# A layer's out-projection, norm and MLP after the cross attention as a stream of their own, one body later

### What is the reference?

```python
x = _L0_xcond_ref(x, cond_1024, ctx_1024, ...)   # then _L1, _L2, _L3
# one layer (layer 3):
x_norm = _ln(x, norm1_w) * (1 + sc_msa) + sh_msa
self_out = _attn(q, k, v, attn_mask[None, None]).reshape(b, s, d) @ attn_out_W
x = x + g_msa * self_out
xc = _ln(x, normc_w) * (1 + sc_x) + sh_x
cross = _attn(qc, kc, vc, cond_kv_mask[:, None, None, :]).reshape(b, s, d) @ co_W
x = x + g_x * cross
xm = _ln(x, norm2_w) * (1 + sc_mlp) + sh_mlp
h = jax.nn.gelu(xm @ mlp_W1 + mlp_b1, approximate=True)
return x + g_mlp * (h @ mlp_W2 + mlp_b2)
# layer 1 differs: windows of 64 tokens; top_k(scores, 16) in the cross attention;
#   silu(u[..., :512]) * u[..., 512:] in the MLP.  Layer 2: gelu without the approximation.
```

### Which lines change?

The steps of R behind the cross attention (transposes of its output, out-projection, residual, norm, MLP) become a stream M. M of a pair runs one body later than its R, at positions 0 to 0.42, beside R and A of the next two pairs. R keeps its range 0 to 1 with fewer steps. H, whose pair in the next layer needs M's result of the same body, moves to 0.45 to 0.85, and there is one more body at the end. M has its own small tiles and a tile `gact` of its own; the room comes from loading layer 2's weights into layer 0's place once layer 0's last M is through. GpSimd scales the weights of the second projection and of the MLP late in R. The operations on the data are the same.

```diff
-W_AT, W_ALL = offsets(WIDTHS)
+W_SRC, _ = offsets(WIDTHS)
+
+W_AT, W_ALL = offsets([WIDTHS[0], WIDTHS[1], {}, WIDTHS[3]])
+W_AT[2] = offsets([WIDTHS[2]])[0][0]
...
+def out_proj_uses():
+    yield from ([("S", ("ot", t))] for t in range(TT))
+    yield [("S", ("onT",))]
+    yield [("S", ("pr",))]
+
+
 def r_uses(l, b):
 
-    def project_out(i):
-        yield from ([("S", ("ot", i, t))] for t in range(TT))
-        yield [("S", ("onT", i))]
-        yield [("S", ("pr", i))]
-
     yield [("S", ("gate",)), ("S", ("kv",))]
-    yield from project_out(0)
+    yield from out_proj_uses()
     yield []
-    yield [("S", ("nT", 1))]
+    yield [("S", ("nT",))]
     yield [("S", ("q",))]
     if l == 1:
         for i in range(G * TT + TAIL + 1):
@@ -145,9 +149,13 @@
         yield [("S", ("cT",))]
         for r in range(HG + 1):
             yield ([("P", ("cs", r, p)) for p in range(2)] if r < HG else []) + ([("S", ("co", r - 1))] if r else [])
-    yield from project_out(1)
+
+
+def m_uses(l, b):
+
+    yield from out_proj_uses()
     yield []
-    yield [("S", ("nT", 2))]
+    yield [("S", ("nT",))]
     yield from ([("P", ("m1", c))] for c in range(4 if l == 1 else 2))
     yield [("S", ("m2",))]
 
@@ -175,7 +183,7 @@
     yield [("S", ("v",))]
 
 
-USES = {"A": a_uses, "R": r_uses, "Y": y_uses, "H": h_uses}
+USES = {"M": m_uses, "R": r_uses, "A": a_uses, "Y": y_uses, "H": h_uses}
...
     if which == "R":
         return spread(n, 0.0, 1.0)
+    if which == "M":
+        return spread(n, 0.0, 0.42)
...
     if n == 0:
         return []
-    lo = 0.4 if others.get("Y", (0,))[0] == 1 else 0.1
-    return spread(n - 1, lo, lo + 0.4) + [0.9]
+    return spread(n - 1, 0.45, 0.85) + [0.9]
 
 
 def bodies():
 
-    for i in range(-3, len(SEQ)):
-        at = {"R": i, "A": i + 1, "Y": i + 2, "H": i + 3}
+    for i in range(-3, len(SEQ) + 1):
+        at = {"M": i - 1, "R": i, "A": i + 1, "Y": i + 2, "H": i + 3}
         yield {s: SEQ[n] for s, n in at.items() if 0 <= n < len(SEQ)}
 
 
 def order_of(body):
 
-    steps = [(at, "RAHY".index(s), s) for s, lb in body.items() for at in places(s, lb, body)]
+    steps = [(at, "MRAHY".index(s), s) for s, lb in body.items() for at in places(s, lb, body)]
     return [s for _, _, s in sorted(steps)]
...
+        gact = sb("gact", [P, 4 * N])
+        mstat = sb("mstat", [P, TT * 6])
+        mmv = sb("mmv", [P, TT * 2])
+        mveps = sb("mveps", [P, TT])
+        mrstd = sb("mrstd", [P, TT])
+        mrden = sb("mrden", [P, TT * H])
...
+        mon, moT = gact[:, 0:N], gact[:, 3 * N:4 * N]
...
-        gact = ptc
...
+            def weights_of_layer_2():
+                sp.wait_ge(*is_read("M", 0, B - 1, "m2"))
+                n, lo = sum(WIDTHS[2].values()), W_SRC[2]["mod"]
+                sp.dma_start(w[:, W_AT[2]["mod"]:W_AT[2]["mod"] + n], a["w"][:, lo:lo + n]).then_inc(loaded_w[2], 16)
+
             for body in bodies():
+                if body.get("R") == (1, 1):
+                    weights_of_layer_2()
...
+            def end(l, b):
+                yield from out_proj("M", l, b, 1, oec, ("R", l, b, "to" if l == 1 else "co", G - 1), wcproj[:, :],
+                                    "plain" if l == 1 else "rounds", mon, moT)
+                yield from norm_T("M", l, b, mz_ready, mon)
                 n_m1 = 4 if l == 1 else 2
                 for c in range(n_m1):
-                    key = ("R", l, b, "m1", c)
+                    key = ("M", l, b, "m1", c)
                     pair = take(*key)
                     for u in range(2):
                         chunk = c * C + u * HID if l == 1 else (2 * c + u) * C
-                        mm = pe.matmul(pair[:, u * N:(u + 1) * N], wcol(l, "m1", chunk), hT[:, :],
+                        mm = pe.matmul(pair[:, u * N:(u + 1) * N], wcol(l, "m1", chunk), moT,
                                        start=True, stop=True)
                     mm.then_inc(*filled(*key))
                     yield
                 for c in range(n_m1 - 2, n_m1):
-                    pe.wait_ge(*is_read("R", l, b, "m1", c))
+                    pe.wait_ge(*is_read("M", l, b, "m1", c))
                 pe.wait_ge(gated.sem, gated.value(l, b, 3))
-                key = ("R", l, b, "m2")
+                key = ("M", l, b, "m2")
                 bank = take(*key)
                 for t in range(TT):
                     for c in range(4):
@@ -933,7 +963,7 @@
                 mm.then_inc(*filled(*key))
                 yield
 
-            run({"R": rest, "A": attention, "Y": ahead, "H": head}, second_prologue)
+            run({"M": end, "R": rest, "A": attention, "Y": ahead, "H": head}, second_prologue)
...
                             g = j // TT
+                            if g == 0:
+                                act.wait_ge(*is_full("M", *before(l, b), "ot", TT - 1))
                             copy(oec[:, g * N:(g + 1) * N], ("R", l, b, "to", g))
...
+                        if r == 1 and before(l, b):
+                            act.wait_ge(*is_full("M", *before(l, b), "ot", TT - 1))
                         if r > 0:
                             copy(oec[:, (r - 1) * N:r * N], ("R", l, b, "co", r - 1))
...
+                def weights_of_the_end():
+                    if before(l, b):
+                        pool.wait_ge(*is_read("M", *before(l, b), "m2"))
+                    weights(1)
+                    weights(2)
+                    pool.wait_ge(gated.sem, gated.value(l, b, 2))
+                    pool.wait_ge(z_ready.sem, z_ready.value(l, b, 4))
+                    add_bias(l, b, 1, xbias)
+
+                pool.wait_ge(*is_read("R", l, b, "gate"))
+                weights(0)
+                pool.wait_ge(gated.sem, gated.value(l, b, 1))
+                pool.wait_ge(yz_ready.sem, yz_ready.value(l, b, 4))
+                add_bias(l, b, 0, xbias)
+                pool.wait_ge(*is_read("R", l, b, "kv"))
+                pool.tensor_tensor(kblk[:, :].rearrange("p (h k) -> p h k", h=HG),
+                                   kcT[:, :].unsqueeze(1).broadcast_to([P, HG, LC]),
+                                   headmask4[:, :].unsqueeze(2).broadcast_to([P, HG, LC]), ALU.mult)\
+                    .then_inc(kblk_ready.sem, 1)
...
+                pool.wait_ge(gated.sem, gated.value(l, b, 3))
+                pool.wait_ge(mz_ready.sem, mz_ready.value(l, b, 4))
+                add_bias(l, b, 2, mxbias)
...
+                if before(l, b):
+                    dve.wait_ge(gated.sem, gated.value(*before(l, b), 3))
...
+            def end(l, b):
+                nv = [0]
+
+                def step(ins):
+                    nv[0] += 1
+                    ins.then_inc(mvstep.sem, 1)
+                    dve.wait_ge(mvstep.sem, mvstep.value(l, b, nv[0]))
+
+                yield from out_proj("M", l, b, step, None if l == 3 else col(l, "kvc", 1), mrden, mon, moT, xbias, 2)
+                yield from norm("M", l, b, 2, step, (mstat, mmv, mrstd), (mvar_ready, mrstd_ready, mz_ready), mon, moT)
...
-                residual(2, ("R", l, b, "m2"))
-                assert nv[0] == vstep.per[l], nv[0]
-                yield
-
-            run({"R": rest, "A": attention, "Y": ahead, "H": head}, second_prologue)
+                residual(l, b, ("M", l, b, "m2"), mxbias, 1)
+                assert nv[0] == mvstep.per[l], nv[0]
+                yield
+
+            run({"M": end, "R": rest, "A": attention, "Y": ahead, "H": head}, second_prologue)
```

More of the change, by code:

```diff
@@ L573, in second_prologue @@
                 pe.wait_ge(loaded, 16 * N_LOADS)
-                for l in (0, 2):
-                    pe.wait_ge(loaded_w[l], 16)
+                pe.wait_ge(loaded_w[0], 16)
                 pe.wait_ge(vstep.sem, CTX_NORM)
@@ L769, in attention @@
                     yield
[L771 to L786, removed]
-                        yield
[L788 to L794, removed]
-                    bank = take(*key)
-                    for t in range(TT):
-                        mm = pe.matmul(bank[:, t * C:(t + 1) * C], oT[:, t * P:(t + 1) * P], weight,
-                                       start=True, stop=True)
@@ new lines, in out_proj @@
+            def out_proj(which, l, b, i, src, last, weight, order, tokens, channels):
+                pe.wait_ge(*is_read(*last))
+                for t in range(TT):
+                    key = (which, l, b, "ot", t)
+                    bank = take(*key)
+                    for g in range(G):
+                        if order == "rounds":
+                            to = bank[:, :].rearrange("p (g r n) -> p r g n", g=G, r=HG)[:, g]
+                        elif order == "paired":
+                            to = bank[:, :].rearrange("p (u g n) -> p g u n", u=2, g=G)[:, g]
+                        else:
+                            to = bank[:, g * P:(g + 1) * P]
+                        mm = pe.transpose(to, src[:, g * N + t * P:g * N + (t + 1) * P], ident[:, :])
@@ L799, in out_proj @@
```

(105 more changed lines are left out.)

99 lines of the change are left out of this document (27 added, 72 removed).

### Where does the old version spend its time?

The page is one execution under the profiler, slowest core; times in us unless marked ns, Lnnn a source line. Parts: engine busy times, 40 slices in busy tenths (PEclk is TensorE's granted clock), DMA queues, the critical chain, the costliest instruction groups (busy, mean ns, idle before and its releaser), DMA issues.

```text
span 2193.2 us, 26778 instructions
## 1 busy us (share of the span) xinstructions
PE 1760.8 (80%) x9714; PEld 720.3 (33%) x9750; DVE 1207.1 (55%) x4073; ACT 768.3 (35%) x962; POOL 292.9 (13%) x373
## 2 busy tenths in 40 slices
PE   3887888786867958878978888887979888898966
PEld 1312232323443534533532332323232332323232
DVE  4887464414128338359579774647566474644131
ACT  0063435450313303303325434253434435354512
POOL 1002010202022022121021010111111020101010
PEclk8588878886775665765786797788889999899866
DMA  5101000000000000100010110001010100100000
GB/s 205 45 27 34 15 17 1 3 0 8 1 1 1 1 0 1 42 2 15 1 31 15 31 42 14 17 15 31 15 31 15 31 1 20 27 1 12 1 5 5
DMA packets 23370, 42.99 MB, mean 20 GB/s; under 512 B 5883, under 2 KB 16187, under 8 KB 22856
## 3 DMA queue, kind: packets, MB, share of 16 engines
q1 hardware_dynamic: 22520, 34.92, 5.9%
q10 hardware_dynamic: 720, 6.36, 0.7%
HBM read 30.18 MB, written 11.08 MB: 19 GB/s over the span
## 4 chain that ended last, share of the span: by engine, by line
PE 62%; DVE 24%; issue 6%; ACT 4%; POOL 2%; DMA 1%; SPq 1%; DVEq 0%; ACTq 0%; POOLq 0%
PE ps L766 9%; DVE mx L1449 5%; PE ps L661 4%; PE ps L748 4%; PE ps L920 4%; PE ps L839 4%; PE ps L843 3%; PE ps L785 3%; PE ps L852 3%; PE ps L931 3%; ACT ptc L1061 3%; PE ps L816 2%; PE ps L600 2%; DVE ps L1446 2%; PE ps L753 2%
## 5 line engine op out<-in xcount | busy, mean ns | idle before, releaser
L1005 ACT ACTIVATE pt<-ps 128x1024 f32<-128x1024 f32 x384 | 390.3, 1023 | 457.7 <-PE ps L748 282.2
L1449 DVE TENSOR_REDUCE mx<-ps 128x1 f32<-128x512 f32 x512 | 324.4, 683 | 179.8 <-PE ps L661 179.3
L661 PE MATMUL ps<-kstack,qstack 48*128 48x512 bf16 x768 | 219.5, 451 | 40.9 <-DVE mx L1449 14.9
L1446 DVE CUSTOM_DVE_ANT_0 ps<-ps,smask 128x512 f32<-128x512 f32 x256 | 171.8, 714 | 139.8 <-PE ps L661 139.7
L766 PE MATMUL ps<-pt,vs 128*16 128x512 f32 x1536 | 227.5, 667 | 0.4 <-ACT pt L1005 0.4
L748 PE MATMUL ps<-qstack,kstack 51*128 51x512 bf16 x768 | 171.7, 425 | 43.5 <-ACT ptc L1061 36.2
L1520 DVE RECIPROCAL rden<-ps 128x16 f32<-128x16 f32 x128 | 32.2, 252 | 243.5 <-PE ps L785 243.3
L1159 POOL TENSOR_SCALAR veps<-mv 128x4 f32<-128x4 f32 x32 | 7.3, 230 | 1070.7 <-DVE mv L1502 1070.7
L661 PEld LDWEIGHTS ps<-kstack,qstack 48*128 48x128 bf16 x768 | 49.8, 96 | 271.2 <-issue 151.1
L839 PE MATMUL ps<-qT,kblk 32*77 32x512 f32 x384 | 103.6, 788 | 9.8 <-ACT ptc L1061 8.2
L1539 DVE TENSOR_TENSOR x<-ps,x 128x512 f32<-128x512 f32 x48 | 33.1, 690 | 142.3 <-PE ps L931 118.4
(11 more groups left out here) (206 smaller groups left out, 2670.5 us busy)
## 6 DMA issues: line engine op xcount, KB each, us to landing
qk_parts<-split SPq DMA_DIRECT2D x72, 128.0 KB, 2.4
qstack<-qk_parts SPq DMA_DIRECT2D x48, 96.0 KB
kstack<-qk_parts SPq DMA_DIRECT2D x48, 96.0 KB
qstack<-qk_parts SPq DMA_DIRECT2D x48, 64.0 KB
kstack<-qk_parts SPq DMA_DIRECT2D x48, 64.0 KB
w<-in_w ACTq DMA_DIRECT2D x1, 1856.0 KB, 11.7
w<-in_w ACTq DMA_DIRECT2D x1, 1728.0 KB, 20.1
qstack<-qk_parts SPq DMA_DIRECT2D x48, 32.0 KB
```

Of the source, the lines that this page charges most:

```text
L661: pe.matmul(take(*key)[:, :], qstack[r:r + STACK_Q, j * N + t * P:j * N + (t + 1) * P], kstack[r:r + STACK_Q, j * N:(j + 1) * N], start=Tr ...
L1005: act.activation(pt[:, o_p:o_p + 2 * N], bank_of(*key)[:, :], ACT.Exp, scale=SCALE)\
L1446: dve.tensor_tensor_reduce(bank[:, :], bank[:, :], smask[:, t * N:(t + 1) * N], 1.0, TAKEN, ALU.add, ALU.max, m1).then_inc(*emptied(*key))
L1449: dve.tensor_reduce(m1, bank[:, :], AX_X, ALU.max).then_inc(*emptied(*key))
```

### What were the times without the change?

| | |
|---|---|
| median of three runs | 2197.04 us (2195.17 to 2200.74) |
| profiled execution | 2195.27 us, span 2193.2 us |
| mean granted clock of TensorE | 0.788 of full speed |
| PE busy | 1760.8 us, 80% of the span |
| PE weight load / DVE / ACT / POOL busy | 33% / 55% / 35% / 13% |
| chain that ended last | PE 62%, DVE 24%, issue 6%, ACT 4% |

### What did the forecast say?

The prediction took TensorE to bound the kernel, with a bare stretch ending each body. Its terms, -74 - 29 + 43 + 20 = -40 us, gave 2157 us, range 2105 to 2210, chance of faster 0.70.

### Faster or slower?

Change in run time: -5.6%.

| | before | changed |
|---|---|---|
| median | 2196.11 us (6 runs, 2188.53 to 2202.70) | 2078.35 us (6 runs, 2064.73 to 2081.62) |
| ratio to before | 1 | 0.9441 (0.9412 to 0.947) |
| span of the profiled execution | 2193.2 us | 2064.5 us |
| PE busy / idle | 1760.8 / 432.4 us | 1703.0 / 361.5 us |
| mean granted clock | 0.788 | 0.808 |

The change makes the kernel 118 us faster by the medians. The profiled executions are 128.7 us apart, since the changed one lies at the fast end of its runs. The products are the same, so the 128.7 us are 71 us less idle time of TensorE and 58 us less busy time for the same work.

A forecast was written before the change was run, and what follows sets the result against it.

The forecast's parts named there:

- A body ends with a bare stretch, and moving its work out fills it: Body ends: second norm, MLP and residual run unaccompanied, 19 us in layer 3; beside the next self attention their waits go.
- The two waits of the moved chain, 74 us: TensorE's waits for the second norm's normalized x, 50 us, and before the MLP's last product, 23.6 us, vanish: -74 us.
- The waits that come back in the last rounds of cross attention, 43 us: Self attention's scores wait behind cross attention's exponential, 1.2 us each, three more in each of 12 bodies: +43 us.
- The clock, 29 us: A tail's 12.9 us of TensorE work takes about 11 us at the preceding stretch's clock, 16 times: -29 us.
- Table loads, 20 us: MLP activation between exponentials: 24 more pairs of table loads, 62 us of ScalarE, a third reaching TensorE: +20 us.
- The way to the other side, layer 1 at the low clock: Layer 1's moved products cost 9 us more a body, table loads 42 more: about 2230 us; slower had chance 0.19.

### Why the prediction of the time was wrong, and its direction right

**Outcome and main cause.** A change that moves the steps behind the cross attention one body later, spread over 42% of it, was forecast at 2157 us, range 2105 to 2210, from 2197. It measured 2078 us, 0.944 of before, outside the range; the direction was right. The main cause is that the moved steps stand one by one between the other steps: TensorE finds other work in their waits, and they in turn fill waits of the steps ahead of the next pair's cross attention. With the moved steps put back behind the rest in their own body, where they have its last 31%, the kernel took 2179 us. With them in the next body, all beside self attention but packed into 14% of it, it took 2160 us. Spread over 42%, it takes 2078 us. So 17 of the 118 us are not due to the place at all, the place with the packing gives 19, and the spreading 82. The last two are no clean split, since the packed kernel also gives the steps less room than they had in their own body. In the packed kernel TensorE idles for 401 us and is at the lower clock for 931; spread, for 361 and 793.

**The step that failed.** The forecast let the change act on the moved chain alone: its waits, -74 us, and its products at a better clock, -29, with 43 and 20 us coming back. That is 11 us less idle time and 29 us less busy time. The profiles show 71 and 58. The moved chain gave 26 us of its waits and nothing of its products; most of the gain is in steps outside the moved chain, which stood in no term.

**"A body ends with a bare stretch, and moving its work out fills it."** Wrong in the second half. In layer 3 the last 19 us before had 6.1 us idle; the last 21 us after have 6.0, now in the last rounds of cross attention. The idle time went from the body ahead of it: 11.3 us of 103 before, 5.1 us of 91 after.

**The two waits of the moved chain, 74 us.** Over-credited. The wait of the second norm went only from 54.9 us to 42.5, not to nothing: norm statistics, the root on GpSimd and the scaling still follow each other, and the few steps beside them do not cover 3 to 4 us. The wait ahead of the MLP's last product was 23.6 us, 16 times; after the change the waits there that the profile lists sum to 10.1. Together some 26 us came in, not 74.

**What was left out.** Three waits of steps outside the moved chain fell, together by 41 us. TensorE's wait for the norm ahead of the cross attention fell from 36.4 to 17.6 us. That one hangs on the moved steps, which now stand between that norm's steps: with the moved steps packed ahead of it, and the norm in the same position, it was 45.6 us. The wait for the norm that starts a layer fell from 27.7 to 19.5 us, and one of window attention's waits, once in each of its four bodies, from 35.3 to 21.1. With the moved steps back in their own body these two were 15.3 and 25.9 us, so most of their fall belongs to the other parts of the change.

**The waits that come back in the last rounds of cross attention, 43 us.** The size nearly fits, by luck. The forecast had self attention's scores wait three times more in each of 12 bodies behind cross attention's exponential. That very wait fell, from 36.2 us in 30 places to 1.4. What came is another one: the changed kernel waits 27.2 us for the exponential ahead of the product with the values (3.1 before) and 23.2 us for copies of the last rounds' results (1.4 before on the transposes), about 46 us more. The two kinds take each other's place: with self attention stretched over the last rounds the first was back at 33.6 us and the wait ahead of the values fell to 3.6. Net that is 11 us instead of 43. Of all idle time at self attention's scores, though, only 15 us went (43.5 to 28.9), since waits for the moved chain's activation and others appeared there; counted so, the net is 31 us.

**The clock, 29 us.** This step failed too. It priced the moved products at the better clock, and they got no cheaper: the MLP's first products went from 98.7 to 94.1 us and its last from 60.9 to 66.6. The last ones had run at the full clock in the bare stretch already. PE busy fell by 58 us elsewhere, most of it in the scores of cross attention with their mask, which did not move: 284 us before, 234 after. With the moved steps in their own body they took 263 us and packed 249. That waits lower the clock is shown apart from any move of work: with 15 products put into the two waits of each body's end of the old kernel, time at the lower level fell by 72 us and the kernel took 0.992 of before (0.989 to 0.995), though it did more work; eight product records behind the wait of 3.3 us took 3.70 us instead of 5.87. This agrees with the Trainium skill, "TensorE: Matmul & The Clock Gate", Part 1, where the default state is the throttled one and activity releases it. Which waits held the clock down for cross attention's scores no run shows.

**Table loads, 20 us.** Too high, but small. The change adds 32 loads (48 were expected), 41 us of ScalarE. With Exp for every activation, 63 loads fewer, the kernel was 9 to 21 us faster, so the added ones cost some 5 to 11 us if all count alike. That the loads lie mostly in ScalarE's idle time, since it is busy for 39% of the span, is argued, not shown. A load takes 1283 ns in the trace, as the Trainium skill has it in "ScalarE: Activation LUTs", What ACT_TABLE_LOAD costs; the page counts about 2.66 us for a switch with its drain, and by that a larger share would be hidden.

**The way to the other side, layer 1 at the low clock.** It came in part. The forecast gave it 9 us more for the moved products in each of four bodies, and about 2230 us in all (its terms add up to 2235). In layer 1 the MLP's last products did go from 15.2 to 21.0 us and its first from 37.5 to 38.3, but these are sums over the four bodies, some 7 us where the forecast would have had 36. Layer 1 kept its clock of 0.68 and gained 9 us of 630. With the chain packed it was the layer that suffered most, 660 us instead of 621.

**What stays open.** About 17 us of the gain remain with the steps back in their own body. They belong to the later place of the first norm and q, k, v, to the separate tiles or to the later scaling of weights on GpSimd; no run parts these. Nor does one say why cross attention's scores got cheaper. By bodies, layer 0 gains 76 us and layer 2 gains 38, in part because layer 0's bodies hold one moved chain fewer than before (alone at the kernel's end such a chain takes 27 us); the rest of the difference is not tested.

### What carries over to other kernels?

When a chain of dependent steps is interleaved with other work, company alone is not enough: the same chain beside self attention gave 36 us packed and 118 us spread. Look at two dependent chains together, since each can fill the other's waits; here the chain that did not move lost more by the packing (28 us of waits at its norm) than the moved one (20 us). Look for the gain of a better clock in all products and not only in those that move. Price a wait of TensorE twice where the trace shows the clock falling behind it, and compare new waits with those that vanish elsewhere before adding them. Before stretching an independent stream to fill a gap, ask which buffers its end frees: with self attention ending at 0.99 of a body instead of 0.86 the whole gain was lost, and the queue that loads its next inputs waited 157.5 us for it instead of 16.0.

### What did the runs show of the hardware beyond expectation?

- In a body's end in layer 3, the products behind a wait of 3.3 us ran at a granted clock of 0.63 (5.87 us), and those behind the next wait, of 1.4 us, at 1.00 (3.81 us).
- Work that is thrown away paid for itself: 240 products more, 57 us of TensorE's time in its waits, and the kernel 18 us faster.
- The same changed kernel varied by 17 us between runs (2064.73 to 2081.62); the run with a span of 2064.5 us had a clock of 0.808, another with one of 2077.8 us a clock of 0.799.
